# Half-tile exponentials in four banks, and another order of scores and maxima, in a four-layer attention network

**Profile.** The page is one execution under the profiler, slowest core; times in us unless marked ns, Lnnn a source line. Parts: engine busy times, 40 slices in busy tenths (PEclk is TensorE's granted clock), DMA queues, the critical chain, the costliest instruction groups (busy, mean ns, idle before and its releaser), DMA issues. The chain is left out here.

```text
span 2794.0 us, 35216 instructions
## 1 busy us (share of the span) xinstructions
PE 2445.2 (88%) x12167; PEld 1695.1 (61%) x12167; DVE 1523.1 (55%) x1790; ACT 1039.2 (37%) x1493; POOL 1252.8 (45%) x728
## 2 busy tenths in 40 slices
PE   5657999998699979969999987897798799999888
PEld 3544555555599976535556546656665455555567
DVE  3545666664444447746666645343476566666434
ACT  2432444443245432224444441132321244444335
POOL 1213767665033324537676750000254376766513
PEclk8767999999799989979999997657899799999979
DMA  4663232220244432032323200001310323222023
GB/s 123 190 172 85 55 73 61 67 60 8 55 120 111 119 83 58 13 81 58 72 56 76 52 21 10 31 30 44 91 53 18 82 55 73 61 67 61 6 70 110
DMA packets 147969, 190.66 MB, mean 68 GB/s; under 512 B 70091, under 2 KB 115301, under 8 KB 147845
## 3 DMA queue, kind: packets, MB, share of 16 engines
q1 hardware_dynamic: 147844, 189.03, 26.8%
HBM read 154.64 MB, written 19.66 MB: 62 GB/s over the span
## 5 line engine op out<-in xcount | busy, mean ns | idle before, releaser
L920 DVE TENSOR_REDUCE L_neg_max<-L_ps_max 128x1 fp32r<-128x1500 f32 x336 | 578.2, 1721 | 518.8 <-PE L_ps_max L787 518.8
L972 POOL TENSOR_TENSOR L_total<-L_total,L_prob 125x896 f32<-125x896 f32 x288 | 611.6, 2123 | 65.3 <-ACT L_prob L892 29.7
L892 ACT ACTIVATE L_prob<-L_ps_s 125x896 f32<-125x896 f32 x432 | 387.1, 919 | 499.9 <-PE L_ps_s L815 499.9
L787 PE MATMUL L_ps_max<-L_k_all,L_q 128*128 128x500 f32 x1008 | 321.6, 429 | 94.8 <-DVE L_neg_max L920 57.4
L812 PE MATMUL L_ps_s<-L_q,L_k_all 128*125 128x448 f32 x1152 | 346.1, 382 | 10.7 <-ACT L_prob L892 10.1
L825 PE MATMUL L_ps_v<-L_prob,L_kv 125*64 125x448 f32 x1728 | 354.2, 545 | 0.0
L787 PEld LDWEIGHTS L_ps_max<-L_k_all,L_q 128*128 128x128 f32 x1008 | 182.4, 198 | 213.1 <-DVE L_neg_max L920 122.2
L972 POOL TENSOR_TENSOR L_total<-L_prob 125x896 f32<-125x896 f32 x48 | 101.9, 2122 | 402.7 <-ACT L_prob L892 402.7
L812 PEld LDWEIGHTS L_ps_s<-L_q,L_k_all 128*125 128x125 f32 x1152 | 202.4, 187 | 127.1 <-issue 68.8
L825 PEld LDWEIGHTS L_ps_v<-L_prob,L_kv 125*64 125x64 f32 x1728 | 115.3, 136 | 177.1 <-issue 162.4
L972 POOL TENSOR_TENSOR L_total<-L_total,net_hT 125x896 f32<-125x896 f32 x96 | 205.5, 2140 | 14.1 <-ACT net_hT L892 0.5
(11 more groups left out here) (404 smaller groups left out, 4270.1 us busy)
## 6 DMA issues: line engine op xcount, KB each, us to landing
L_k_all<-kv_high SPq DMA_DIRECT2D x96, 375.0 KB, 6.4
L_kv<-kv_rows SPq DMA_DIRECT2D x48, 375.0 KB
L0f_gate<-gates SPq DMA_DIRECT2D x72, 224.0 KB, 3.7
net_h_high<-L_q SPq DMA_DIRECT2D x48, 224.0 KB
net_h_low<-kv_low SPq DMA_DIRECT2D x24, 375.0 KB
L_k_low<-kv_low SPq DMA_DIRECT2D x24, 375.0 KB
L3f_gate<-gates SPq DMA_DIRECT2D x16, 448.0 KB, 3.8
rope_raw<-in_ctx SPq DMA_DIRECT2D x16, 375.0 KB
```

The costliest lines, as they stand in the source:

```text
L787: last = nc.tensor.matmul(ps_max[:, c, 0:MC], net.q[:, b, j * P:(j + 1) * P], k_all[b % 3][:, c * MC:(c + 1) * MC], start=True, stop=True)
L892: nc.scalar.activation(prob[(TL * b + t) % NP].rearrange("p (c q) -> p c q", c=2), ps_s[0:KP, t % 2, :, 0:CH], ACT.Exp).then_inc(exp_done, 1)
L920: nc.vector.tensor_reduce(neg_max[b % 2][:, j:j + 1], ps_max[:, :, 0:MC], AX.XY, ALU.max, negate=True).then_inc(max_done, 1)
L972: nc.gpsimd.tensor_tensor(total[b % 2][:], prob[TL * b % NP] if t == 1 else total[b % 2][:], prob[(TL * b + t) % NP], ALU.add).then_inc(po ...
```

**Old kernel.**

| | us |
|---|---|
| median of three runs (2788.7 to 2800.26) | 2795.81 |
| the profiled execution | 2795.76 |
| its span in the trace | 2794.0 |
| TensorE busy with matmuls | 2445.2 |
| VectorE busy | 1523.1 |
| GpSimd busy | 1252.8 |
| ScalarE busy | 1039.2 |
| one steady batch of L0, 488.81 to 516.39 | 27.58 |
| in it: TensorE, GpSimd, VectorE, ScalarE busy | 26.85, 19.17, 17.67, 12.63 |
| one exponential of 125 x 896 (mean) | 0.919 |

**Reference program.**

```python
    q_r = jnp.einsum('bshq,hqr->bhsr', q_big, W_qr)
    k_r = jnp.einsum('bld,hdr->bhlr', kv_rope, W_kr)
    scores = jnp.einsum('bhsr,bhlr->bhsl', q_r, k_r)
    attn = jax.nn.softmax(scores, axis=-1)
    ctx_c = jnp.einsum('bhsl,bld->bhsd', attn, kv_rope)
```

**Change tried.** A score tile of 896 queries is handled as two halves of 448. Each half is two matmuls into a bank of its own out of four, with its own wait and its own exponential. TensorE's order has three score tiles or a group of four value tiles between two sets of maxima, and a set of the batch after next moves to the end of a batch. In a layer's first batch the odd sets of maxima use three of the four score banks. The order of VectorE follows.

```diff
-        ps_s = ps("ps_s", [P, 2, 2, 512])
+        ps_s = ps("ps_s", [P, 4, 512])
...
-        def tiles(b, t):
-
-            return TL * b + t + 1
+        def halves(b, t, c):
+
+            return 2 * (TL * b + t) + c + 1
...
-                if NM * b + j:
-                    pe.wait_ge(max_done, NM * b + j)
+                apart = b == 0 and j % 2
+                if b or j >= 2:
+                    pe.wait_ge(max_done, NM * b + j if b else j - 1)
                 for c in range(3):
-                    last = nc.tensor.matmul(ps_max[:, c, 0:MC], net.q[:, b, j * P:(j + 1) * P],
+                    last = nc.tensor.matmul((ps_s if apart else ps_max)[:, c, 0:MC], net.q[:, b, j * P:(j + 1) * P],
...
-                if tiles(b, t) > 2:
-                    pe.wait_ge(exp_done, tiles(b, t) - 2)
-                if t == 5 and b:
-                    pe.wait_ge(tot_done, b)
                 for c in (0, 1):
-                    nc.tensor.matmul(ps_s[0:KP, t % 2, c, 0:CH], k_all[b % 3][:, t * KP:(t + 1) * KP],
+                    n = halves(b, t, c)
+                    if n > 4:
+                        pe.wait_ge(exp_done, n - 4)
+                    if t == 7 and c == 0 and b:
+                        pe.wait_ge(tot_done, b)
+                    nc.tensor.matmul(ps_s[0:KP, (n - 1) % 4, 0:CH], k_all[b % 3][:, t * KP:(t + 1) * KP],
                                      net.q[:, b, c * CH:(c + 1) * CH], start=True, stop=False)
-                for c in (0, 1):
-                    last = nc.tensor.matmul(ps_s[0:KP, t % 2, c, 0:CH], k_low[b % 2][:, t * KP:(t + 1) * KP],
-                                            q_max[b % 2][:, c * CH:(c + 1) * CH], start=False, stop=True)
-                last.then_inc(score_mm, 1)
+                    nc.tensor.matmul(ps_s[0:KP, (n - 1) % 4, 0:CH], k_low[b % 2][:, t * KP:(t + 1) * KP],
+                                     q_max[b % 2][:, c * CH:(c + 1) * CH], start=False, stop=True).then_inc(score_mm, 1)
...
-                pe.wait_ge(exp_done, tiles(b + 1, 3) if b + 1 < B else tiles(b, TL - 1))
+                pe.wait_ge(exp_done, halves(b + 1, 5, 0) if b + 1 < B else halves(b, TL - 1, 1))
...
             for j in range(NM):
                 maxima(0, j)
+            maxima(1, 0)
             max_row(0)
-            maxima(1, 0)
+            maxima(1, 1)
             pe.wait_ge(ones_set, 2)
             for b in range(B):
-                scores(b, 0)
-                maxima(b + 1, 1)
-                scores(b, 1)
-                scores(b, 2)
+                for t in (0, 1, 2):
+                    scores(b, t)
                 maxima(b + 1, 2)
-                scores(b, 3)
-                scores(b, 4)
+                for t in (3, 4, 5):
+                    scores(b, t)
                 maxima(b + 1, 3)
                 if b:
                     totals(b - 1)
                 values(b, 0)
-                scores(b, 5)
                 maxima(b + 1, 4)
-                scores(b, 6)
-                scores(b, 7)
+                for t in (6, 7, 8):
+                    scores(b, t)
                 maxima(b + 1, 5)
-                scores(b, 8)
                 values(b, 4)
                 maxima(b + 1, 6)
-                scores(b, 9)
-                scores(b, 10)
-                scores(b, 11)
+                for t in (9, 10, 11):
+                    scores(b, t)
                 maxima(b + 2, 0)
                 max_row(b + 1)
                 values(b, 8)
+                maxima(b + 2, 1)
             totals(B - 1)
...
-                nc.scalar.activation(prob[(TL * b + t) % NP].rearrange("p (c q) -> p c q", c=2), ps_s[0:KP, t % 2, :, 0:CH],
-                                     ACT.Exp).then_inc(exp_done, 1)
+                    nc.scalar.activation(prob[(TL * b + t) % NP][:, c * CH:(c + 1) * CH],
+                                         ps_s[0:KP, (halves(b, t, c) - 1) % 4, 0:CH], ACT.Exp).then_inc(exp_done, 1)
```

More of the change, by code:

```diff
@@ L767, in _ @@
             for b in range(2, B):
-                sp.wait_ge(score_mm, TL * (b - 1))
+                sp.wait_ge(score_mm, 2 * TL * (b - 1))
                 load_low(b)
@@ L796, in max_row @@
                 if b:
-                    pe.wait_ge(exp_done, tiles(b - 1, TL - 2))
+                    pe.wait_ge(exp_done, halves(b - 1, TL - 2, 1))
                 for j in range(TT):
-                    last = nc.tensor.matmul(ps_s[0:1, 0, j // 4, (j % 4) * P:(j % 4 + 1) * P], neg_max[b % 2][:, j:j + 1],
+                    last = nc.tensor.matmul(ps_s[0:1, j // 4, (j % 4) * P:(j % 4 + 1) * P], neg_max[b % 2][:, j:j + 1],
                                             net.ident_r[:], start=True, stop=True)
@@ L806, in scores @@
                     pe.wait_ge(row_done, b + 1)
-                if tiles(b, t) > 2:
-                    pe.wait_ge(exp_done, tiles(b, t) - 2)
-                if t == 5 and b:
-                    pe.wait_ge(tot_done, b)
                 for c in (0, 1):
-                    nc.tensor.matmul(ps_s[0:KP, t % 2, c, 0:CH], k_all[b % 3][:, t * KP:(t + 1) * KP],
+                    n = halves(b, t, c)
[4 more added lines that the diff above has]
+                    nc.tensor.matmul(ps_s[0:KP, (n - 1) % 4, 0:CH], k_all[b % 3][:, t * KP:(t + 1) * KP],
                                      net.q[:, b, c * CH:(c + 1) * CH], start=True, stop=False)
-                for c in (0, 1):
-                    last = nc.tensor.matmul(ps_s[0:KP, t % 2, c, 0:CH], k_low[b % 2][:, t * KP:(t + 1) * KP],
-                                            q_max[b % 2][:, c * CH:(c + 1) * CH], start=False, stop=True)
-                last.then_inc(score_mm, 1)
+                    nc.tensor.matmul(ps_s[0:KP, (n - 1) % 4, 0:CH], k_low[b % 2][:, t * KP:(t + 1) * KP],
+                                     q_max[b % 2][:, c * CH:(c + 1) * CH], start=False, stop=True).then_inc(score_mm, 1)
             def values(b, first):
                 for t in range(first, first + 4):
-                    pe.wait_ge(exp_done, tiles(b, t))
+                    pe.wait_ge(exp_done, halves(b, t, 1))
                     if t == 0 and b:
@@ L832, in totals @@
                 pe.wait_ge(dve_added, KD * (b + 1))
-                pe.wait_ge(exp_done, tiles(b + 1, 3) if b + 1 < B else tiles(b, TL - 1))
+                pe.wait_ge(exp_done, halves(b + 1, 5, 0) if b + 1 < B else halves(b, TL - 1, 1))
                 for c in (0, 1):
-                    last = nc.tensor.matmul(ps_s[c * DC:(c + 1) * DC, 1, 0, 0:CH], net.ones[0:KP, 0:DC],
+                    last = nc.tensor.matmul(ps_s[c * DC:(c + 1) * DC, 2, 0:CH], net.ones[0:KP, 0:DC],
                                             total[b % 2][:, c * CH:(c + 1) * CH], start=True, stop=True)
@@ L877, in row @@
                 act.wait_ge(row_mm, b + 1)
-                nc.scalar.activation(q_max[b % 2][DC:DC + 1, :], ps_s[0:1, 0].rearrange("p a k -> p (a k)")[:, 0:NQ],
+                nc.scalar.activation(q_max[b % 2][DC:DC + 1, :], ps_s[0:1, 0:2].rearrange("p a k -> p (a k)")[:, 0:NQ],
                                      ACT.Copy).then_inc(row_done, 1)
             def exponentials(b, t):
-                act.wait_ge(score_mm, tiles(b, t))
                 n = TL * b + t - NP
[L884 to L891, removed]
-                nc.scalar.activation(prob[(TL * b + t) % NP].rearrange("p (c q) -> p c q", c=2), ps_s[0:KP, t % 2, :, 0:CH],
-                                     ACT.Exp).then_inc(exp_done, 1)
+                for c in (0, 1):
+                    act.wait_ge(score_mm, halves(b, t, c))
+                    if n >= 0 and c == 0:
+                        act.wait_ge(pv_mm, n + 1)
+                        was, tile = n // TL, n % TL
+                        if tile <= KA:
+                            act.wait_ge(pool_added, KA * was + max(tile, 1))
+                        else:
+                            act.wait_ge(dve_added, KD * was + tile - KA)
+                    nc.scalar.activation(prob[(TL * b + t) % NP][:, c * CH:(c + 1) * CH],
+                                         ps_s[0:KP, (halves(b, t, c) - 1) % 4, 0:CH], ACT.Exp).then_inc(exp_done, 1)
             def take_totals(b):
@@ L898, in take_totals @@
                     act.wait_ge(inv_done, b)
-                nc.scalar.activation(tot[:], ps_s[:, 1, 0, 0:CH], ACT.Copy).then_inc(tot_done, 1)
+                nc.scalar.activation(tot[:], ps_s[:, 2, 0:CH], ACT.Copy).then_inc(tot_done, 1)
             row(0)
@@ L904, in _ @@
                     exponentials(b, t)
-                    if t == 4 and b:
+                    if t == 5 and b:
                         take_totals(b - 1)
@@ L919, in maximum @@
                 dve.wait_ge(max_mm, NM * b + j + 1)
-                nc.vector.tensor_reduce(neg_max[b % 2][:, j:j + 1], ps_max[:, :, 0:MC], AX.XY, ALU.max,
-                                        negate=True).then_inc(max_done, 1)
+                three = (ps_s if b == 0 and j % 2 else ps_max)[:, 0:3, 0:MC]
```

(24 more changed lines are left out.)

**After the run.** Run time went down by 3.8%.

The changed kernel takes 2691.93 us (median of four runs, 2684.86 to 2692.53) against 2795.25 us before: ratio 0.9621, 95% interval 0.9605 to 0.9636. It is 103 us faster; 78 us were forecast, and the time lies just under the range. In its profiled execution (2691.61 us) the span is 2689.8 us.

What follows compares the result with a forecast made beforehand. TensorE was taken to set the pace in the three latent attention layers, with matmuls in 26.85 of a batch's 27.58 us. Gains of 65 + 25 less 12 leave 78 us: 2718 us predicted, range 2692 to 2758.

Steps and rivals of the forecast that it cites:

- The waits removed: Steady attention batches: three score tiles cover VectorE, so most TensorE waits go; about 1.4 us a batch, times 47, 65 us.
- The remainder: Steady attention batches: a small part of the waits, near 4 a batch at 0.46 us, stays; no size of its own.
- The cost of the halves: ScalarE's exponentials: half tiles take 0.54 us, a tile 1.09 instead of 0.92 us; waits cost about 12 us in all.
- The layer starts: First maxima of each layer: with two sets of banks VectorE alone paces them; 8 us a layer, 25 us in all.
- The way to slower: Attention batches: halves pace TensorE at 1.09 us a tile, 12 times 0.27 us a batch, about 2855 us; slower 0.03.

**Why the forecast had the direction right and the size too small.**

**The main cause.** The change removed the short waits between TensorE's groups, and it took two of its parts together to do so. A steady batch, in us:

| | whole tiles, two pairs of banks | half tiles, four banks |
|---|---|---|
| one or two score tiles between sets of maxima | 27.59 | 27.17 |
| three score tiles or a value group between them | 27.87 | 25.87 |

The new order alone makes the batch 0.28 us longer: it trades three waits for a set of maxima and one for an exponential against four for an exponential. The half tiles alone shorten it by 0.42 us, about the price of the one wait for an exponential. Both shorten it by 1.72 us, because the longer runs hide VectorE's 1.72 us reduction and the four banks let ScalarE keep up within a run. With the whole tiles put back the kernel took 2781.94 us, with the old order put back 2740.86 us, with both parts 2691.93 us.

**The waits removed: about 1.4 us a batch after a small remainder, 65 us in all.** The waits were found in the right place and their price was right: the forecast put one at 0.46 us; a wait for maxima cost 0.45 us with the old order put back, and a wait for the exponential of a whole tile 0.51 us with the whole tiles put back. The remainder is the term that was mis-sized most. Four waits at 0.46 us are 1.84 us a batch; the forecast counted 1.4 us of them and gave no row for the rest. There is no remainder: steady waits on maxima and on exponentials are gone from the list, and a steady batch became 1.72 us shorter (27.59 to 25.87 us). The batches after each layer's first became 75.5 us shorter in all (67.10 + 4.92 + 3.43), 10.5 us more than forecast.

**The cost of the halves: 0.54 us each, so 1.09 us a tile, and some 12 us lost to ScalarE.** This is the step whose mechanism failed. The duration is right and the use of it wrong. ScalarE's timeline in two stretches after, with the last half of the first run by itself, then in one before:

```profile
440.07 2.73 ACT L890 ACTIVATE L_prob<-L_ps_s 125x448 f32<-125x448 f32 x6 [0.73 <-PE L_ps_s L816]
443.21 2.73 ACT L890 ACTIVATE L_prob<-L_ps_s 125x448 f32<-125x448 f32 x6 [0.41 <-PE L_ps_s L816]
...
446.86 0.54 ACT L897 ACTIVATE L_tot<-L_ps_s 128x448 f32<-128x448 f32 x1 [0.92 <-PE L_ps_s L835]
```

```profile
442.20 0.59 ACT L890 ACTIVATE L_prob<-L_ps_s 125x448 f32<-125x448 f32 x1
```

```profile
510.15 0.92 ACT L892 ACTIVATE L_prob<-L_ps_s 125x896 f32<-125x896 f32 x1 [3.93 <-PE L_ps_s L815]
510.98 0.92 ACT L892 ACTIVATE net_hT<-L_ps_s 125x896 f32<-125x896 f32 x1
```

The first of six halves starts at 440.07 and the last at 442.20, so they start 2.13 / 5 = 0.43 us apart, though one takes 0.54 to 0.59 us. A tile in two halves thus takes 0.86 us of a busy ScalarE, and not 1.09 us; whole tiles follow each other after 0.83 us. Splitting costs about 0.03 us a tile. TensorE makes a half in 0.41 us (two matmuls whose starts are 0.20 to 0.21 us apart), so ScalarE falls behind by 0.02 us a half, and the set of maxima behind each run (0.68 us) gives it more than that back: it is idle for 0.41 us before the second run. The list of TensorE's waits has only three for an exponential in the three layers, 1.6 us in all, where 12 us had been set aside. The row of before that showed this pace was not used; the duration of one instruction was multiplied instead. The Trainium skill, "ScalarE: Activation LUTs", section "What ACT_TABLE_LOAD costs", says that activations back to back overlap by about 93 ns; the trace agrees for whole tiles with 0.92 - 0.83 = 0.09 us, and shows 0.11 to 0.16 us for the halves.

What was lost at the layers' ends, 4.84 us in all, does not come from ScalarE. The timeline of L0's end, after, then before:

```profile
628.65 13.51 POOL L975 TENSOR_TENSOR L_total<-L_total,L_prob 125x896 f32<-125x896 f32 x6
...
640.63 0.54 ACT L909 ACTIVATE L_raw<-L_ps_v 128x448 f32<-128x448 f32 x1 [2.51 <-PE L_ps_v L825]
...
642.26 2.29 DVE L940 TENSOR_TENSOR L_total<-L_total,net_hT 125x896 f32<-125x896 f32 x2 [11.01 <-POOL L_total L975]
...
644.61 1.65 PE L835 MATMUL L_ps_s<-L_total,net_ones 125*64 125x448 f32 x4 [4.03 <-DVE L_total L940]
```

```profile
663.39 13.51 POOL L972 TENSOR_TENSOR L_total<-L_total,L_prob 125x896 f32<-125x896 f32 x6
...
679.35 0.97 PE L835 MATMUL L_ps_s<-L_total,net_ones 125*64 125x448 f32 x4 [3.17 <-DVE L_total L956]
```

TensorE finishes the last batch 1.1 us sooner, but the last sum of totals needs GpSimd's additions, which run there without a gap and take 13.51 us before and after, and VectorE's two behind them. TensorE waits 4.03 us for them where it waited 3.17 us, and the sum itself takes 1.65 us where it took 0.97 us: the granted clock was 0.55 during the sum (644.61 to 646.26), having fallen at about its start, and 1.00 in the one before the change. Over the three layers the longer waits make 2.6 us and the slower sums 2.3 us.

**The layer starts: two sets of banks for the first maxima, 8 us a layer, 25 us in all.** The mechanism and the size hold: two sets of banks alone are worth 10.3 us a layer (24.84 against 14.54 us with one set put back; that kernel took 2721.77 us), and the set of the next batch's maxima that now stands ahead of the first row costs 1.5 us of it. The net 26.33 us in three layers were forecast as 25. The 4.58 us gained between the first row and the first copy of the values' sum were not forecast.

**The sum.** 65 + 25 - 12 became 75.5 + 30.9 - 4.8 = 101.5 us, where 30.9 is 26.33 + 4.58. All three terms erred the same way: 10.5 us more from the waits, 5.9 us more at the layer starts, and 7.2 us less lost, from another cause than ScalarE. The range had allowed up to 104 us of gain from the earlier median and was missed by less than 0.1 us.

**The way to slower** named in the forecast, halves that pace TensorE at 1.09 us a tile, fails for the same reason as the 12 us: that pace doesn't exist.

**What to carry to other kernels.**

Price a wait between back-to-back matmul groups by the starts around it, not by the idle time that the list shows for it, and check what a new order waits for instead: here lengthening the runs only moved the waits to another engine until the buffers were released in finer pieces. To see whether an engine keeps up, take the spacing of its instructions in a full queue; the duration of one that stands alone charges the overlap too. At a layer's start, with nothing to interleave, a second set of banks is worth the shorter of the two alternating steps each time.

**What the runs showed of the hardware that was not expected.**

A wait that the profile lists with 0.18 to 0.24 us of idle TensorE costs 0.45 to 0.51 us. With the old order put back, a matmul of the scores is recorded busy for 0.36 us, but a set of maxima that need not wait starts 0.21 us behind its start. A wait loses this overlap of 0.15 us beside the 0.18 us that are listed, and the set behind it takes 0.11 us longer (0.79 instead of 0.68 us). This last part may lie in the weight load, which no run shows by itself. Without a wait the load runs ahead of its matmul; the timeline after shows the load of a set of maxima 0.20 us ahead:

```profile
452.78 0.62 PEld L788 LDWEIGHTS L_ps_max<-L_k_all,L_q 128*128 128x128 f32 x3
...
452.98 0.85 PE L788 MATMUL L_ps_max<-L_k_all,L_q 128*128 128x500 f32 x3
```

Behind a wait, load and matmul are recorded 0.01 us apart (452.30 and 452.31 us with the old order put back), after 0.56 us of idle weight loading. The Trainium skill, "TensorE: Matmul & The Clock Gate", section "Step-by-step: what each phase is for", says that TensorE pulls a weight load ahead of the matmuls in flight; the trace agrees where nothing waits.

The denser start of a layer did not bring the higher clock closer to the first scores of L0. Windows of L0's start, after: length, then busy us of TensorE, its weight loads, VectorE, ScalarE and GpSimd, granted clock, share and rate of DMA.

```profile
212.00:228.00 16.00, 12.07 (x24) 6.96 (x25) 11.76 (x7) 0.00 (x0) 0.00 (x0) 0.50 0.88 172
228.00:235.00 7.00, 5.93 (x21) 4.74 (x19) 3.44 (x2) 3.87 (x6) 0.00 (x0) 0.50 0.21 76
235.00:260.00 25.00, 25.00 (x124) 16.25 (x124) 12.84 (x8) 12.10 (x26) 18.97 (x9) 1.00 0.22 49
```

TensorE was recorded busy for 12.07 of 16 us and then 5.93 of 7 us, and still had 0.50 of its clock, the level of 1.2 GHz (before, 11.39 of 25 us from 213 to 238). 1.00, the level of 2.4 GHz, came at about 235.1 us, 3.4 us behind the first scores at 231.72; before the change it came 1.1 us behind them. In the other two layers it came 2.3 and 2.4 us behind them after the change, and 1.2 and 5.6 us before it, so the runs show no fixed distance. In the first scores a matmul follows after 0.37 us, later after 0.20 us.
